# Involution: the row ring and three taps filled by accumulating DMAs, the middle tap on GpSimd

**Profiler page.** One profiled execution on the slowest core, in us unless ns is written; L12 is line 12 of the kernel. 1 busy time (PEld: TensorE's weight loads), 2 busy tenths in 40 slices (PEclk: granted clock), 3 DMA queues, 4 the chain that ended last, 5 costly groups with the idle time before them and its releaser, 6 DMA issues.

```text
span 773.7 us, 15110 instructions; the slowest of 8 cores (768.8 to 773.7 us)
## 1 busy us (share of the span) xinstructions
PE 692.3 (89%) x5630; PEld 583.4 (75%) x5630; DVE 646.4 (84%) x863; ACT 546.7 (71%) x1129; POOL 504.4 (65%) x336
## 2 busy tenths in 40 slices
PE   1006899999999999999997999999998999999997
PEld 0003699899999999999985888888886777777775
DVE  5767699999999999999996999999995455555555
ACT  0000577777777777777763888888886999999994
POOL 0500499999999999999994666666661444544443
PEclk9999999999999999999999999999999999999999
DMA  8991000000000000000003989998998465565562
GB/s 249 316 316 68 1 2 1 1 2 1 1 2 1 1 2 1 1 2 1 2 1 89 194 188 206 207 202 198 201 187 172 150 210 194 196 215 191 193 217 110
DMA packets 109680, 86.97 MB, mean 112 GB/s; under 512 B 70692, under 2 KB 87976, under 8 KB 109608
## 3 DMA queue, kind: packets, MB, share of 16 engines
q1 hardware_dynamic: 109608, 86.01, 41.8%
HBM read 35.39 MB, written 33.82 MB: 89 GB/s over the span
## 4 chain that ended last, share of the span: by engine, by line
PE 63%; POOL 13%; DVE 10%; DMA 5%; SPq 5%; issue 2%; ACT 2%; POOLq 0%; DVEq 0%; ACTq 0%
PE ps L1260 18%; PE ps L1384 10%; PE ps L1228 8%; POOL arena L468 8%; PE ps L1433 7%; DVE arena L1009 5%; PE ps L1254 5%; POOL arena L464 4%; PE ps L1173 4%; DMA X<-x_in 4%; SPq L364 4%; PE ps L1213 4%; PE ps L1445 3%; DVE arena L931 2%; PE ps L1247 1%
## 5 line engine op out<-in xcount | busy, mean ns | idle before, releaser
L931 DVE TENSOR_TENSOR arena<-ps,arena 128x1536 f32<-128x1536 f32 (+1 forms) x192 | 291.6, 1568 | 6.4 <-PE ps L1254 6.0
L443 POOL TENSOR_TENSOR place<-arena 128x1536 f32<-128x1536 f32 x32 | 110.9, 3465 | 57.4 <-DVE arena L931 57.2
L478 POOL TENSOR_TENSOR arena<-arena 128x512 f32<-128x512 f32 x64 | 81.2, 1269 | 101.3 <-ACT arena L712 101.3
L1260 PE MATMUL ps<-consts,arena 128*128 128x128 f32 x912 | 115.8, 275 | 1.5 <-DVE arena L931 1.0
L1260 PEld LDWEIGHTS ps<-consts,arena 128*128 128x128 f32 x912 | 100.8, 140 | 14.6 <-ACT X L585 10.4
L443 POOL TENSOR_TENSOR arena<-arena 128x1536 f32<-128x1536 f32 x31 | 107.8, 3477 | 5.5 <-DVE arena L931 5.4
L1364 PE MATMUL ps<-arena 128*128 128x258 f16 x768 | 95.6, 273 | 4.2 <-DMA arena<-arena 1.9
L1353 PE MATMUL ps<-wk_parts,arena 128*128 128x256 f16 x768 | 95.6, 275 | 3.5 <-POOL arena L468 3.5
L1384 PE MATMUL ps<-arena,place 128*128 128x512 f16 x384 | 88.4, 379 | 0.0
L1353 PEld LDWEIGHTS ps<-wk_parts,arena 128*128 128x128 f16 x768 | 75.6, 99 | 14.3 <-POOL arena L468 4.3
L1364 PEld LDWEIGHTS ps<-arena 128*128 128x128 f16 x768 | 73.7, 96 | 16.3 <-issue 2.9
(11 more groups left out here) (160 smaller groups left out, 1365.5 us busy)
## 6 DMA issues: line engine op xcount, KB each, us to landing
x_store<-arena SPq DMA_DIRECT2D x64, 256.0 KB, 2.8
arena<-x_store SPq DMA_DIRECT2D x64, 256.0 KB, 3.1
out_dram<-X SPq DMA_DIRECT2D x31, 512.0 KB, 3.1
X<-x_in SPq DMA_DIRECT2D x13, 1024.0 KB, 26.4
X<-x_in SPq DMA_DIRECT2D x6, 512.0 KB, 17.2
arena<-arena SPq DMA_TRANSPOSE x64, 3.3
consts<-consts_in SPq DMA_DIRECT2D x1, 616.0 KB
out_dram<-X SPq DMA_DIRECT2D x2, 256.0 KB, 2.1
```

The costliest lines, as they stand in the source:

```text
L443: nc.gpsimd.tensor_tensor(total, prod[:, rows, 0:KW, :], prod[:, rows, 2 * KW:TAPS, :], ALU.add).then_inc(sum_two, 1)
L478: nc.gpsimd.tensor_tensor(q_sb[:, par, h, :], q_sb[:, par, h, :], q_act[:, par, h, :], ALU.add).then_inc(q_ready, 1)
L931: return nc.vector.tensor_tensor(prod[:, r:r + 2, tap:tap + taps, :].rearrange("p r k (g c) -> p r k g c", c=GC), tap_weights(pair)[:, h, ...
L1260: return mm(ps[:, INV_BANK + r // 2, o:o + P], source, turns[:, KERNEL_COLS[k % KW], :], start=start, stop=stop, is_transpose=True)
```

**Old kernel.**

- median of 3 runs: 774.43 us (774.23 to 774.95)
- profiled execution: 775.53 us; span 773.7 us
- busy share of the span: PE 89%, DVE 84%, ACT 71%, POOL 65%
- involution stage, about 84 to 411 us: DMA near idle
- HBM rate in the load slices: up to 316 GB/s
- DMA rate in the attention slices: 150 to 217 GB/s

**Task.**

```python
# per image: x is (C=256, H=128, W=128) float32
def involution(x, w1, b1, wd, bd, w2, b2):            # K = 3, G = 16 groups of 16 channels
    y = einsum('oc,bchw->bohw', w1, x) + b1           # 256 -> 64 channels
    y = depthwise_conv3x3(y, wd) + bd                 # zero padded
    w = einsum('oc,bchw->bohw', w2, y) + b2           # 144 = 16 groups x 9 taps, per pixel
    out = 0
    for kh in range(3):
        for kw in range(3):
            out += pad(x)[:, :, kh:kh+H, kw:kw+W] * w[:, :, kh, kw]   # weight shared by a group's 16 channels
    return out

x = x + involution(group_norm(x, 32 groups), ...)
x = x + linear_attention(group_norm(x), ...)          # softplus q and k, 8 heads
```

**Change tried.** The ring has twelve rows. ScalarE writes the negated mean into four of them (`ring_mean`), and a DMA issued by GpSimd adds a block of the image to them, from `x_turned`, a second copy of the input that the host lays out with columns first. The factor 1/std moves out of the ring: into w1 for `y_of`, which reads the raw image, and into ScalarE's last activation for the result. `fill`, `normalise` and `xt_out` are gone.

VectorE makes eight taps in three operations (`middle`, `below`, `above`). GpSimd makes the ninth from a copy of its weights in SBUF (`centre_weights`, `centre_taps`), adds two of the three middle taps into the sums (`add_taps`), and issues a DMA that adds the three `above` taps to the sums (`add_rows`). TensorE transposes four sets per pair, one middle tap (`gather_direct`) and the three sums (`gather`). For the last two pairs GpSimd or TensorE takes the place of the adding DMA. PSUM has three result banks where it had two.

Core of the diff:

```diff
-RING = 8
+RING_BLOCKS = 3
+RING = RING_BLOCKS * BR
 ROWT = CH
-ARENA = RING * ROWT + BR * TAPS * CH
-FILLS = BR * HALVES // 4
+TAP_SET = 2 * KW * CH
+SUM_SLOTS, TERM_SLOTS, MIDDLE_SLOTS = 3, 2, 2
+ARENA = RING * ROWT + (SUM_SLOTS + TERM_SLOTS + MIDDLE_SLOTS - 1) * TAP_SET
 PAIRS = ROWS // 2
+ADDED_TAPS = (2, 2)
+DMA_PAIRS = PAIRS - 2
...
+        tap_sets = [place[:, :]] + [arena[:, at:at + TAP_SET] for at in range(RING * ROWT, ARENA, TAP_SET)]
+        tap_sets = [words.rearrange("p (r k c) -> p r k c", r=2, k=KW) for words in tap_sets]
+        sums, terms, middles = [tap_sets[n] for n in (4, 1, 2)], [tap_sets[n] for n in (3, 0)], [tap_sets[n] for n in (5, 6)]
...
-                def add_products(s, pair):
-                    rows, total = slice(2 * pair, 2 * pair + 2), sums[pair]
-                    pool.wait_ge(mult_two, 2 * s + pair + 1)
-                    if pair == 0 and s > 0:
-                        pool.wait_ge(inv_ready, BR * (s - 1) + 2)
-                    nc.gpsimd.tensor_tensor(total, prod[:, rows, 0:KW, :], prod[:, rows, 2 * KW:TAPS, :], ALU.add).then_inc(sum_two, 1)
-                    pool.wait_ge(mult_done, 2 * s + pair + 1)
-                    pool.wait_ge(sum_two, 2 * s + pair + 1)
-                    nc.gpsimd.tensor_tensor(total[:, :, 0, :], total[:, :, 0, :], prod[:, rows, KW, :], ALU.add).then_inc(sum_done, 1)
-                for q in range(PAIRS - 1):
-                    add_products(q // 2, q % 2)
+                def centre_taps(s, pair):
+                    p = 2 * s + pair
+                    pool.wait_ge(centre_out, p + 1)
+                    if p >= MIDDLE_SLOTS:
+                        pool.wait_ge(direct_done, p - MIDDLE_SLOTS + 1)
+                    if pair == 0:
+                        pool.wait_ge(ring_ready[s % RING_BLOCKS], 16 * (s // RING_BLOCKS + 1))
+                    row = 2 * p % RING
+                    nc.gpsimd.tensor_tensor(halves_first(middles[p % MIDDLE_SLOTS][:, :, KW - 1, :]),
+                                            centres[:, pair, :, :, :].unsqueeze(4).to_broadcast([P, 2, 2, GROUPS, GC // 2]),
+                                            halves_first(ring[:, row:row + 2, :]), ALU.mult).then_inc(centre_done, 1)
+                def ring_rows_in(b):
+                    pool.wait_ge(ring_set, b + 1)
+                    slot = b % RING_BLOCKS
+                    nc.gpsimd.dma_start(ring[:, slot * BR:(slot + 1) * BR, :].rearrange("p r c -> p (r c)"), x_turned[:, b, :],
+                                        accum_op=ALU.add).then_inc(ring_ready[slot], 16)
+                def add_taps(p):
+                    pool.wait_ge(below_done, p + 1)
+                    total, taps = sums[p % SUM_SLOTS], ADDED_TAPS[p % 2]
+                    nc.gpsimd.tensor_tensor(total[:, :, 0:taps, :], total[:, :, 0:taps, :], middles[p % MIDDLE_SLOTS][:, :, 0:taps, :],
+                                            ALU.add).then_inc(taps_added, 1)
+                def add_rows(p):
+                    pool.wait_ge(mult_done, p + 1)
+                    pool.wait_ge(taps_added, p + 1)
+                    nc.gpsimd.dma_start(sums[p % SUM_SLOTS].rearrange("p r k c -> p (r k c)"), terms[p % TERM_SLOTS].rearrange("p r k c -> p (r k c)"),
+                                        accum_op=ALU.add).then_inc(rows_added[p % TERM_SLOTS], 16)
+                ring_rows_in(0)
+                ring_rows_in(1)
+                for s in range(NB):
+                    for pair in range(2):
+                        p = 2 * s + pair
+                        centre_taps(s, pair)
+                        if pair == 1 and ahead(s, 2):
+                            ring_rows_in(s + 2)
+                        if p < DMA_PAIRS:
+                            add_taps(p)
+                            add_rows(p)
+                        elif p == DMA_PAIRS:
+                            pool.wait_ge(mult_done, p + 1)
+                            total = sums[p % SUM_SLOTS]
+                            nc.gpsimd.tensor_tensor(total, total, terms[p % TERM_SLOTS], ALU.add).then_inc(end_added, 1)
...
-            def normalise(b, par):
+            def ring_mean(b):
+                act.wait_ge(mean_mm, 1)
                 if b >= 2:
-                    act.wait_ge(xt_mm, FILLS * (b - 1))
-                for h in range(HALVES):
-                    ins = nc.scalar.activation(
-                        xn[:, par, h, :, :].rearrange("p r c -> p (r c)"), X[:, h, bass.ds(b * BP, BP)],
-                        ACT.Identity, bias=gn_shift[:, h:h + 1], scale=gn_rstd[:, h:h + 1])
-                ins.then_inc(xn_ready, 1)
+                    act.wait_ge(mult_done, 2 * b - 3)
+                    act.wait_ge(centre_done, 2 * (b - RING_BLOCKS) + 2 if b >= RING_BLOCKS else 1)
+                slot = b % RING_BLOCKS
+                nc.scalar.copy(ring[:, slot * BR:(slot + 1) * BR, :], ps[:, MEAN_BANK, 0:CH].unsqueeze(1).to_broadcast([P, BR, CH])).then_inc(ring_set, 1)
+            def centre_weights(p):
+                act.wait_ge(w_ready, p + 1)
+                if p >= 2:
+                    act.wait_ge(centre_done, p - 1)
+                nc.scalar.copy(centres[:, p % 2, :, :, :], middle_weights(p % 2)).then_inc(centre_out, 1)
...
-            def xt_out(b, par, f):
-                if 2 * b - 2 + f > 0:
-                    act.wait_ge(mult_done, 2 * b - 2 + f)
-                if b == 0 and f == 0:
-                    act.wait_ge(ring_clear, 1)
-                act.wait_ge(xt_mm, FILLS * b + f + 1)
-                r = par * BR + 2 * f
-                nc.scalar.copy(ring[:, r:r + 2, :].rearrange("p r c -> p (r c)"), ps[:, XT_BANK + f, :]).then_inc(xt_evac, 1)
...
+                                               ACT.Identity, bias=gn_mean[:, h:h + 1], scale=gn_rstd[:, h:h + 1], accum_out=x1_lines[:, h, bass.ds(q, 1)])
...
-                def products(s, par, pair):
-                    row, r = BR * s + 2 * pair, 2 * pair
-                    dve.wait_ge(w_ready, 2 * s + pair + 1)
-                    if s > 0:
-                        dve.wait_ge(last_used, row - 2)
-                        dve.wait_ge(sum_done, 2 * s - 1 + pair)
-                    here = BR * par + r
-                    def ring_rows(start):
-                        return row_pair(ring, start, (start + 1) % RING)
-                    def multiply(tap, taps, h, start):
+                def products(s, pair):
+                    p = 2 * s + pair
+                    dve.wait_ge(centre_out, p + 1)
+                    here = 2 * p % RING
+                    middle, below, above = middles[p % MIDDLE_SLOTS], sums[p % SUM_SLOTS], terms[p % TERM_SLOTS]
+                    def multiply(products_to, taps, h, start):
                         return nc.vector.tensor_tensor(
-                            prod[:, r:r + 2, tap:tap + taps, :].rearrange("p r k (g c) -> p r k g c", c=GC),
+                            products_to[:, :, 0:taps, :].rearrange("p r k (g c) -> p r k g c", c=GC),
                             tap_weights(pair)[:, h, :, 0:taps * GROUPS].rearrange("p r (k g) -> p r k g", g=GROUPS).unsqueeze(4).to_broadcast([P, 2, taps, GROUPS, GC]),
-                            ring_rows(start).unsqueeze(2).to_broadcast([P, 2, taps, CH]).rearrange("p r k (g c) -> p r k g c", c=GC),
+                            row_pair(ring, start % RING, (start + 1) % RING).unsqueeze(2).to_broadcast([P, 2, taps, CH]).rearrange("p r k (g c) -> p r k g c", c=GC),
                             ALU.mult)
-                    if s == 0 and pair == 0:
-                        dve.wait_ge(xt_evac, 1)
-                    first = multiply(0, KW, 0, (here - 1) % RING)
-                    last_pair = s == NB - 1 and pair == 1
-                    if last_pair:
-                        first.then_inc(end_first, 1)
-                        dve.wait_ge(edge_clear, 1)
-                    else:
-                        dve.wait_ge(xt_evac, FILLS * s + pair + 2)
-                    if s > 0 and pair == 1:
-                        dve.wait_ge(inv_ready, row - 2)
-                    multiply(2 * KW, KW, 1, here + 1).then_inc(mult_two, 1)
-                    middle = nc.vector.tensor_tensor(
-                        halves_first(prod[:, r:r + 2, 2 * KW - 1, :]),
-                        middle_weights(pair).unsqueeze(4).to_broadcast([P, 2, 2, GROUPS, GC // 2]),
-                        halves_first(ring_rows(here)), ALU.mult)
-                    if last_pair:
-                        middle.then_inc(end_middle, 1)
-                    multiply(KW, KW - 1, 2, here).then_inc(mult_done, 1)
-                def step(s, par):
-                    if not ahead(s, 0):
-                        return
-                    products(s, par, 0)
-                    products(s, par, 1)
-                nc.vector.memset(ring[:, RING - 1, :], 0.0).then_inc(ring_clear, 1)
+                    if p == 0:
+                        dve.wait_ge(ring_ready[0], 16)
```

(233 more changed lines are left out.)

100 lines of the change are left out of this document (54 added, 46 removed).

**Forecast.** The prediction took GpSimd and the adding transfers to hold back part of VectorE's 38 us gain in the involution stage. At 4.73 us per pair, 64 x 0.34 = 22 us would go, giving 752 us, range 734 to 800.

**Effect.** Change in run time: +3.8%.

The changed kernel takes 804.4 us (median of four; 802.1 to 805.9 in the three that are compared) against 774.3 us before: 1.038 times the time, interval 1.0345 to 1.0414. The profiled execution took 805.86 us with a span of 804.1 us.

What follows compares the result with a forecast made beforehand.

Steps and rivals of the forecast that it cites:

- a pitch of 4.73 us per pair of rows: Involution stage: likeliest time per pair of image rows, down from about 5.07, saving 64 x 0.34 = 22 us.
- VectorE to 4.46 us and TensorE to 4.2 us per pair: Involution stage: VectorE falls to about 4.46 us without the middle tap, TensorE to about 4.2 without 8 of 24 transposes.
- GpSimd at 4.5 to 5.1 us per pair: Involution stage: GpSimd decides, with 3.6 us of adds and middle tap per pair plus the issues of transfers.
- two thirds of the old add (2.32 us): GpSimd in the involution stage: adding two of three taps costs 2/3 of 3.48 = 2.32 us per pair.
- the middle tap (1.28): GpSimd in the involution stage: 512 products per pair, taken as 1.28 us like the 512-element add.
- one and a half issues of 0.6 to 1.0 us: GpSimd in the involution stage: issuing one and a half adding transfers per pair, estimated at 0.6 to 1.0 us each.
- 228 GB/s for the adding transfers: Involution stage: 786 KB plus 262 KB of ring rows per pair at 4.6 us; plain transfers at 316 GB/s would fit.
- case for a slower kernel: Adding transfers also read their target, move 158 GB/s, take 6.6 us per pair; kernel near 870 us. Chance of slower 0.32.
- The start and end of the stage as even: Involution stage's start and end: a first ring transfer replaces eight transposes and two copies, time staying about even.

**Why the prediction was wrong.**

Forecast were 752 us, 734 to 800, from a pitch of 4.73 us per pair of rows instead of 5.07. Measured were 804.4 us and a pitch of 5.3 to 5.4.

**The main cause.** The work taken from VectorE and TensorE went to GpSimd and the DMA engines, and each of these two needs 5.3 us per pair of image rows or more for its share, where the kernel before took 5.07. With the adding transfer of each pair cut to a third of its bytes, GpSimd alone held the block of two pairs at 10.62 us (792.0 us in all). With GpSimd adding one middle tap of each pair instead of two and the transfers whole, the kernel stayed at 811 to 813 us with a DMA share of 0.99. Only with both reliefs did the pitch fall to 4.65 us per pair, and the kernel to 755 us.

The 30.4 us that the slowest core lost divide so: 9.1 are GpSimd's pitch alone (from the first product to the last 333.0 us with the small transfers, 323.9 before), 9.4 the full transfers on top (342.4), 9.9 the end of the stage, 4.1 its start, and 2.1 come back in the attention stage. So in most blocks of the changed kernel it is GpSimd that sets the time, with a median of 10.62 to 10.65 us on every core, and the transfers lengthen some of them, up to 11.39 us on the slowest core.

**VectorE to 4.46 us and TensorE to 4.2 us per pair: near enough, and not the limit.** The prediction had them there without the middle tap and without a third of the transposes. VectorE's three products take 1.75, 1.75 and 1.21 us, 4.46 in sequence. With both others relieved the pair took 4.65 us, since TensorE there turned one set of four transposes more and was busy 260.00 of 260 us; less four times 0.11 us that is an estimated 4.2.

**GpSimd at 4.5 to 5.1 us per pair: mis-sized, and a step that failed.** The prediction added two thirds of the old add (2.32 us), the middle tap (1.28) and one and a half issues of 0.6 to 1.0 us. Counted from start to start with the small transfers, an issue takes 0.6 us and the middle tap behind it 1.02 to 1.04; both were sized well enough. The add of two taps is what was too small: 2.74 us on average in the changed kernel, 2.66 in one pair of a block and 3.00 in the other, behind the issue of the ring's transfer. And each adding DMA of a pair waits 0.55 us behind the end of the add before it, which the sum had left out. Together a pair takes 4.84 us, with a ring issue 5.78, on average 5.31. With the transfers at a third of their bytes the kernel is still 18 us slower than before, 9 of them by this pitch and 9 by the end of the stage.

**228 GB/s for the adding transfers taken as within reach: the other step that failed.** The page before had no adding transfers, its loads reached 316 GB/s, and the prediction said that nothing showed the rate with an add. With the ring's transfer and that of each pair both adding, it is 195 GB/s at a full share on the slowest core of the changed kernel, and 188 to 197 over the eight cores of the kernel in which GpSimd adds one middle tap of each pair instead of two. The prediction's case for a slower kernel, that an adding transfer reads its target as well and so moves half of 316 GB/s, 6.6 us per pair, ended at 870 us. It pointed the right way and was priced too high: in that same kernel, where GpSimd is relieved, the pair takes 5.3 to 5.5 us over the eight cores. That the add is the cause is shown: with the add taken out of the transfer of each pair the same 768 KB landed in 3.6 and 4.6 us instead of 9.3, and the kernel took 757.0 instead of 812 us. That it is the second read which costs, the traces do not show by themselves. This case should have carried the likeliest time, with a smaller price. The page "Collectives: The Full Stack" of the Trainium skill, under "Why ReduceScatter is half of AllGather", says that an adding transfer is slower because it reads two sources for each write, and puts the ratio at about two. The estimate from this case's runs agrees within SBUF, at 4.6 against 2.2 us per MB; for the ring's transfer from HBM the ratio is smaller, 7.1 against 4.6.

**The start and end of the stage as even: wrong at the end by 8 to 10 us on every core, and at the start on the slowest core by 4.** On average over the cores the first product starts as before (82.8 and 83.2 us). On the slowest core it starts at 87.88 us, the latest of all. TensorE's granted clock there was 0.50 from 72 to 84 us, the lower of its two levels of 1.2 and 2.4 GHz, and the first depthwise matmuls took 4.02 us instead of 2.15:

```profile
79.93 2.15 PE L1228 MATMUL ps<-y,wdiag 128*128 128x256 f16 x18 [0.95 <-ACT y L557]
80.16 4.02 PE L1292 MATMUL ps<-y,wdiag 128*128 128x256 f16 x18 [0.95 <-ACT y L626]
```

The first line is of the kernel before, on its slowest core, the second of the changed one. The changed kernel has fewer of the matmuls that fill TensorE's wait for the statistics, 10 where the kernel before had 16, but the six that are missing come after 72 us; until then both had run about eight. So why the clock fell there is open. Of the other seven cores four kept 1.00 from 72 to 88 us and three stood at 0.87 to 0.89.

At the end the last set of products is started by the middle tap, which GpSimd makes only after a full add of another pair. Below are timeline lines of the changed kernel, then one of the kernel before, then a window of the changed kernel in which the figure after the engines' busy times is the granted clock:

```profile
427.60 3.43 POOL L509 TENSOR_TENSOR arena<-arena 128x1536 f32<-128x1536 f32 x1 [2.25 <-DVE arena L987]
...
430.23 1.75 DVE L987 TENSOR_TENSOR place<-ps,arena 128x1536 f32<-128x1536 f32 x1
430.98 1.08 POOL L466 TENSOR_TENSOR arena<-centres,arena 128x512 f32<-128x512 f32 x1
432.21 7.78 PE L1327 MATMUL ps<-consts,arena 128*128 128x128 f32 x48 [4.21 <-POOL arena L466]
```

```profile
408.49 2.78 PE L1260 MATMUL ps<-consts,arena 128*128 128x128 f32 x24
```

```profile
432.00:436.00 4.00, 3.79 (x18) 3.83 (x19) 0.00 (x0) 0.00 (x0) 0.06 (x1) 0.50 0.00 0
```

The changed kernel has 48 transposes left there, and 12 more from 439.8 us, all of them behind the last product, which ends at 431.98 us; the kernel before had 24. They are also slower. Within the 4.21 us without work TensorE's granted clock fell, it was 0.50 from 432 to 436 us, and the 48 took 7.78 us, 6.7 to 8.4 over the eight cores, where twice the 24 of before would be 5.6. ScalarE's work on the last rows comes after them, until 442.8 us. The end was read from the trace and not tried by a run.

Left open is why one tap fewer on GpSimd, with the transfers whole, made the kernel 8 us slower; its transfers took 9.3 us to land instead of 6.9 and 7.8, so more of them were in flight at once.

**What to carry to other kernels.**

Price work at the engine it goes to, in that engine's own terms, and put DMA down as an engine: an add in a transfer cost 2.1 times a copy here within SBUF and 1.5 times from HBM, and it occupied the issuing GpSimd longer as well. When two units fill up at nearly the same pitch, relieving one shows little or nothing; cross the two reliefs before either is acquitted. Where an operation moves to an engine with a long queue, look at the last iteration too, where its delay is no longer hidden.

**What the runs showed of the hardware.**

- Adding within SBUF took 4.6 us of all 16 DMA engines per MB and copying 2.2; from HBM in 4 KB pieces, eight cores at once, 7.1 and 4.6 us. These are estimates from the busy shares and rates of four kernels.
- The issue of an adding DMA took GpSimd 0.87 us against 0.59 for a copying one of the same shape, and the GpSimd operation behind it ran 1.38 against 1.09 us.
- Between the end of an add on GpSimd and the issue of a DMA that waits for it, GpSimd was idle for at least 0.54 us in each of the 62 pairs, and for less than 0.6 us in 59 of them.
- Behind 4.21 us without work at the end of the stage TensorE's granted clock was 0.50 from 432 to 436 us, and 48 transposes took 7.78 us there; the kernel before had taken 2.78 for 24.
